# Projecting three K/Q/V tiles and one gate tile in every step, with all engine queues laid out anew

## The chip, the cores and the metric

The kernel runs on one core of a Trainium2 chip. The metric is device time in microseconds (us) of one execution. The engines are called PE (TensorE, matrix products), DVE (VectorE), ACT (ScalarE), POOL (GpSimd) and SP (SyncE, which here issues the DMAs). PEld is PE's loading of weights, which runs beside its products. Each engine works through its own queue in the order in which the program was written.

## What is computed

The input `x` has 8 sequences of 512 rows of 256 columns. Three layers follow one another, each added to the stream: half a gated feed-forward, an attention layer with a gated delta rule, and half a feed-forward again. The middle one is the subject here (16 heads of 128):

```python
q = silu(conv(x @ Wq)); k = silu(conv(x @ Wk)) * D ** -0.5; v = silu(conv(x @ Wv))   # conv: 4 taps, causal
alpha = sigmoid(x @ Wa + ba); beta = sigmoid(x @ Wb + bb)
def step(St, inp):                       # one row after the other, per head
    err = St @ k_ - v_
    Sn = a_ * St - b_ * outer(err, k_)
    return Sn, Sn @ q_
o = layernorm(o) * ln_w + ln_b
g = sigmoid(x @ Wg)
return (o * g) @ Wo
```

## The kernel before

The attention layer treats 4 heads (U = 4) of one sequence at a time, which makes 4 head groups x 8 sequences = 32 units `n`, and cuts each into NC = 4 chunks of 128 rows: 128 chunks in all, and chunk `t` has `n, c = divmod(t, NC)`. For each chunk the recurrence is turned into matrix products: `gram_k` and `gram_q` on PE, a triangular inverse built up in six levels (`level_a` on PE, `level` on DVE, `level_b` on PE, `level` on ACT), then `first_solution`, `check_solution`, `residual`, `correction`, `corrected`, and from these the read-out (`read`) and the new state. The path to the new state is `corrected` (DVE L1698), `w_decayed` (ACT L2436), `w_high` (ACT L2445), `w_low` (POOL L1311), `update` (PE L3191 to L3193), `new_state` (DVE), and `state_k` of the next chunk reads it. In `update`, chunks with c = 3 are left out, and in `state_k` those with c = 0. The output is normed, turned, gated and multiplied with `wo16` (`output`, PE L3245).

Beside this the projections of the next unit are made. A projection tile is one head of one kind for 512 rows: `project(t, j, part)` makes it in three parts of two products of 512 columns (PE L3274) in bank `j % 2`. A K, Q or V tile is then taken by `acc` (ACT L2359), by three `tap`s (DVE L1749) and by `silu` (ACT L2369); a gate tile is taken by `gate` (ACT L2383) and `one` (ACT L2392), with nothing on DVE. A unit needs 4 tiles of each kind. Before, step `t` of a unit projects the four tiles of one kind: K at c = 0, Q at c = 1, V at c = 2, the gate at c = 3.

The order of the work is a table: each engine has a function `step(s)` that names, in order, what it does in step `s` and for which chunk, and loops over it (PE from 7 to STEPS - 9); ahead of and behind the loop the calls are written out one by one, mixed with the feed-forward layers. An operation waits only for semaphores, but all behind it in its queue wait with it.

The weights of a head group are held once. At each of the three changes of head group SP reloads them (`load_pairs`, L1156): K, Q, V, gate, and `wo16` at `WO_PLACE`. SP's `step(s)` is `load_cum(s + 1)`, `load_decay(s + 3)`, `turn_k(s + 3)`, `load_pairs(s)`; `turn_k(t)` (L1136) waits until ACT's `key_high` and POOL's `key_low` (L1338) of chunk `t` are through.

Of the kernel before, what the change touches and what calls it, by code (L numbers as in the profile page):

```python
# [13 lines left out]
B, S, H = 8, 512, 256  # L14
# [23 lines left out]
KR = 3  # L38
HL = MT
PER_TURN = 3  # L40
WO_PLACE = KINDS + 2
# [936 lines left out]
def attention_phase(ctx, nc, y_out, stream, z16, kit, mem, bank, first, scratch, w):  # L978
# [9 lines left out]
    def units(b):  # L988
# [28 lines left out]
    tiles = [f"{k}{j}" for k in ("pj", "acc", "tap", "conv", "silu", "gate") for j in range(U)]  # L1017
# [3 lines left out]
        dve="scan at mix y0 y1 res w z mv out " + " ".join(f"{k}{j}" for k in ("tap", "conv") for j in range(U)),  # L1021
        act="rhs16 w16 ends wd t0 lev0 lev1 on oa oh kh qh one "
            + " ".join(f"{k}{j}" for k in ("acc", "silu", "gate") for j in range(U)),
# [64 lines left out]
    def tile_done(t, j):  # L1088

        if t % NC == NC - 1:  # L1090
            return m[f"act_gate{j}"], t // NC + 1
        return m[f"dve_conv{j}"], nk(t) + 1
# [11 lines left out]
    def _(sp):  # L1104
# [34 lines left out]
        def load_pairs(s):  # L1139

            group, place = divmod(s - NC * (B - 1) + 2, NC * B)
# [5 lines left out]
            if kind < KINDS - 1:  # L1147
                for j in range(U):
                    sp.wait_ge(m[f"pe_pj{j}"], NC * (B * group - 1) + kind + 1)
            else:  # L1150
                need(sp, m["pe_wo"], NC * B * group)
# [6 lines left out]
        def step(s):  # L1158
            load_cum(s + 1)
            load_decay(s + 3)  # L1160
            turn_k(s + 3)
            load_pairs(s)

        def load_last(s):

            if s == NC * (SEQ - 5) - 2:
# [6 lines left out]
                for dst, name in ((gs, "gate_scale"), (us, "up_scale")):  # L1173
                    sp.dma_start(dst[:, :], w[name].rearrange("(m p) -> p m", p=P),
                                 allow_slow_non_contiguous=True).then_inc(f["dma_small"], 16)

# [17 lines left out]
        save_part(19)  # L1194
        load_decay(1)
        load_cum(1)
        store_rows(5)
        turn_k(0)
        load_decay(2)
        store_rows(6)  # L1200
        store_rows(7)
        turn_k(1)
        turn_k(2)
        load_decay(3)
        turn_k(3)
        for s in range(1, STEPS):
            step(s)
            load_last(s)
        sp.wait_ge(m["pool_og"], NC * (SEQ - 1))
        sp.dma_start(hds, w["down_scale"].rearrange("(o n) -> o n", o=1).broadcast_to([P, H]))\  # L1210
            .then_inc(f["dma_scale"], 16)
# [7 lines left out]
    def _(pool):  # L1219
# [56 lines left out]
        def scaled_k(t):  # L1276
# [5 lines left out]
            if c == 1:  # L1282
                for j in range(U):
                    pool.wait_ge(m[f"act_silu{j}"], 3 * n + 1)
# [6 lines left out]
        def scaled_q(t):  # L1291
# [4 lines left out]
            if c == 1:  # L1296
                for j in range(U):
                    pool.wait_ge(m[f"act_silu{j}"], 3 * n + 2)
            if t == 1:
                pool.wait_ge(ready["down"], MT * B)  # L1300
            need(pool, m["pe_o"], t)
# [11 lines left out]
        def state(t):  # L1313

            if not known(t) or not 0 < t % NC < NC - 1:
                return
            pool.wait_ge(m["dve_z"], nk(t))
# [49 lines left out]
        def step(s):  # L1367
            query_low(s - 1)
            low(s - 4)
            w_low(s - 3)  # L1370
            scaled_k(s - 2)
            root(s - 3)
            key_low(s)
            system_low(s - 1)
            scaled_q(s - 2)
            state(s - 2)
            strengths(s + 1)
            gated(s - 3)
            system16(s)
            first_inverse(s)  # L1380
# [45 lines left out]
        first_low(5, 0)  # L1426
        first_root(1, 4)
# [8 lines left out]
        strengths(0)  # L1436
# [11 lines left out]
        strengths(1)  # L1448
        first_low(7, 3)
        first_low(7, 4)  # L1450
        first_low(7, 5)
        key_low(0)
        first_added(7)
        system16(0)
        first_inverse(0)
        first_root(1, 7)
        query_low(0)
        scaled_k(1)
        query_low(1)
        system_low(0)  # L1460
        key_low(1)
        system16(1)
        first_inverse(1)
        strengths(2)
        system_low(1)
        key_low(2)
        strengths(3)
        query_low(2)
        system16(2)
        first_inverse(2)  # L1470
        w_low(0)
        scaled_q(1)
        query_low(3)
        root(0)
        state(1)
        key_low(3)
        scaled_k(2)
        system_low(2)
        system16(3)
        first_inverse(3)  # L1480
        w_low(1)
        gated(0)
        strengths(4)
        root(1)
        low(0)
        scaled_q(2)
        system_low(3)
        key_low(4)
        strengths(5)
        gated(1)  # L1490
        system16(4)
        first_inverse(4)
        state(2)
        for s in range(5, STEPS - 8):
            step(s)
        query_low(STEPS - 9)
        scaled_k(STEPS - 10)
        w_low(STEPS - 11)
        low(STEPS - 12)
        root(STEPS - 11)  # L1500
        strengths(STEPS - 7)
        key_low(STEPS - 8)
        scaled_q(STEPS - 10)
        state(STEPS - 10)
        system_low(STEPS - 9)
        system16(STEPS - 8)
        first_inverse(STEPS - 8)
        system_low(STEPS - 8)
        gated(STEPS - 11)
        w_low(STEPS - 10)  # L1510
        query_low(STEPS - 8)
        low(STEPS - 11)
        root(STEPS - 10)
        scaled_k(STEPS - 9)
        key_low(STEPS - 7)
        scaled_q(STEPS - 9)
        system16(STEPS - 7)
        strengths(STEPS - 6)
        first_inverse(STEPS - 7)
        gated(STEPS - 10)  # L1520
        query_low(STEPS - 7)
        root(STEPS - 9)
        low(STEPS - 10)
        system_low(STEPS - 7)
        key_low(STEPS - 6)
# [4 lines left out]
        query_low(STEPS - 6)  # L1530
        w_low(STEPS - 8)
        root(STEPS - 8)
        low(STEPS - 9)
        scaled_k(STEPS - 7)
        system_low(STEPS - 6)
        scaled_q(STEPS - 7)
        key_low(STEPS - 5)
        root2(0)
        state(STEPS - 7)
        gated(STEPS - 8)  # L1540
        query_low(STEPS - 5)
        strengths(STEPS - 4)
        system16(STEPS - 5)
        first_inverse(STEPS - 5)
        w_low(STEPS - 7)
        root(STEPS - 7)
        low(STEPS - 8)
        scaled_k(STEPS - 6)
        scaled_q(STEPS - 6)
        state(STEPS - 6)  # L1550
        key_low(STEPS - 4)
        system_low(STEPS - 5)
        gated(STEPS - 7)
        strengths(STEPS - 3)
        query_low(STEPS - 4)
        system16(STEPS - 4)
        first_inverse(STEPS - 4)
        w_low(STEPS - 6)
        low(STEPS - 7)
        system_low(STEPS - 4)  # L1560
        query_low(STEPS - 3)
        root(STEPS - 6)
        scaled_k(STEPS - 5)
        strengths(STEPS - 2)
        key_low(STEPS - 3)
        scaled_q(STEPS - 5)
        gated(STEPS - 6)
        system16(STEPS - 3)
        first_inverse(STEPS - 3)
        key_low(STEPS - 2)  # L1570
        low(STEPS - 6)
        root(STEPS - 5)
        root2(1)
        system_low(STEPS - 3)
        query_low(STEPS - 2)
        gated(STEPS - 5)
        system16(STEPS - 2)
# [2532 lines left out]
```

## Time and profile before

| | |
|---|---|
| median of 3 runs | 2321.43 us (2321.21 to 2322.35) |
| span of the profiled execution | 2320.9 us |
| busy share PE, PEld, DVE, ACT, POOL | 96%, 72%, 86%, 88%, 87% |
| PE products | 25520 |
| chain that ended last, by engine | PE 74%, DVE 5%, POOL 4%, ACT 3% |

A time for the profiled execution beside its span is not given; the span is 0.5 us under the median. How to read it: busy is the time in which an engine had an instruction under way. The ends of PE's products are modelled and overlap, so for PE the distance from one start to the next says more than the length of one. The rest of the readings is in the rows below; windows and timelines are in us from the start of the span.

### The profile page before, as it was taken

Reading aid. Unit: us, or ns where it says so; the run is one execution under the profiler, and the core shown is the slowest. Engines: PE = TensorE matmul, PEld = TensorE weight load, DVE = VectorE, ACT = ScalarE, POOL = GpSimd, SP = SyncE. Lnnn points to the kernel's source line nnn. Section 1 sums busy time; section 2 is a strip of 40 time slices with the busy share of each in tenths; the row PEclk is TensorE's granted clock in tenths of the full one; section 3 lists DMA queues with packets and bytes.
Section 4 is the critical chain, followed back from the end, with each engine's and each line's share of the span. In section 5 each row is a group of like instructions: output and inputs, shape, how many; then the busy total and the mean of one; then the engine's idle time right before and its main releaser. Section 6 shows DMA issues by size and latency. Waiting matters only on the chain.

```text
span 2320.9 us, 66735 instructions
## 1 busy us (share of the span) xinstructions
PE 2229.9 (96%) x25520; PEld 1660.0 (72%) x25520; DVE 1986.9 (86%) x4283; ACT 2048.7 (88%) x4148; POOL 2020.6 (87%) x2159
## 2 busy tenths in 40 slices
PE   4999999999999899999998999999999999999999
PEld 2555677777777677777776777777767777777765
DVE  8889888889888788888898988888888888888644
ACT  3886899999999899999998999999989999988765
POOL 4875789999999799999998999999998999989875
PEclk8999999999999999999999999999999999999999
DMA  5342122222222122222222211222322231222001
GB/s 140 120 154 70 45 47 47 47 42 44 43 75 56 47 47 48 48 47 48 52 68 53 46 43 44 48 48 47 81 50 43 47 67 41 46 47 47 13 28 46
DMA packets 174236, 128.93 MB, mean 56 GB/s; under 512 B 122848, under 2 KB 135136, under 8 KB 173792
## 3 DMA queue, kind: packets, MB, share of 16 engines
q1 hardware_dynamic: 173920, 124.66, 23.4%
q8 instruction: 205, 3.36, 0.6%
q14 instruction: 111, 0.91, 0.1%
HBM read 85.69 MB, written 13.77 MB: 43 GB/s over the span
## 4 chain that ended last, share of the span: by engine, by line
PE 74%; DVE 5%; POOL 4%; ACT 3%; issue 1%; DMA 0%; SPq 0%; ACTq 0%; POOLq 0%
PE bank L3274 24%; PE bank L3245 7%; PE bank L3098 4%; PE bank L3138 4%; PE bank L3208 3%; PE bank L3343 3%; PE bank L3209 3%; PE bank L3112 3%; DVE k_rows L1749 3%; PE bank L3110 3%; PE bank L3222 2%; PE bank L3036 2%; PE bank L3038 2%; PE bank L3037 2%; PE bank L3381 2%; PE bank L3128 2%
## 5 line engine op out<-in xcount | busy, mean ns | idle before, releaser
L1749 DVE SCALAR_TENSOR_TENSOR k_rows<-bank,k_prm,k_rows 128x509 f32<-128x509 f32 (+2 forms) x1152 | 841.4, 738 | 9.1 <-ACT k_rows L2359 4.5
L3274 PE MATMUL bank<-k_z,k_kqv 128*128 128x512 f16 x2304 | 645.1, 379 | 18.9 <-DVE k_rows L1749 18.6
L2468 ACT ACTIVATE k_wide<-bank 128x512 f16<-128x512 f32 x640 | 374.2, 596 | 43.2 <-PE bank L3112 39.6
L1681 DVE TENSOR_TENSOR k_y<-bank,k_masks 128x256 f16<-128x256 f32 x768 | 315.5, 414 | 71.2 <-PE bank L3098 70.4
L2359 ACT ACTIVATE k_rows<-bank,k_prm 128x512 f32<-128x512 f32 x384 | 297.9, 776 | 28.1 <-PE bank L3274 26.6
L3098 PEld LDWEIGHTS bank<-k_wide 128*128 128x128 f16 x3072 | 154.7, 97 | 152.7 <-ACT k_wide L2468 72.6
L3112 PE MATMUL bank<-k_wide,k_y 128*128 128x64 f16 x3072 | 257.2, 193 | 0.8 <-DVE k_y L1681 0.8
L3110 PE MATMUL bank<-k_y,k_wide 128*128 128x64 f16 x2560 | 236.4, 193 | 5.2 <-DVE k_y L1681 4.9
L1251 POOL TENSOR_TENSOR k_wide<-k_solve,k_ident 128x512 f16<-128x512 f32 x128 | 163.9, 1281 | 83.9 <-DVE k_solve L1660 81.3
L3274 PEld LDWEIGHTS bank<-k_z,k_kqv 128*128 128x128 f16 x2304 | 176.5, 98 | 79.0 <-DVE k_rows L1749 21.8
L3110 PEld LDWEIGHTS bank<-k_y,k_wide 128*128 128x128 f16 x2560 | 191.9, 98 | 56.6 <-DVE k_y L1681 39.9
L2369 ACT ACTIVATE k_rows<-k_rows 128x512 f32<-128x512 f32 x384 | 229.4, 624 | 0.8 <-DVE k_rows L1749 0.8
L3112 PEld LDWEIGHTS bank<-k_wide,k_y 128*128 128x128 f16 x3072 | 203.5, 98 | 22.0 <-DVE k_y L1681 0.9
L3274 PE MATMUL bank<-k_z,k_gate 128*128 128x512 f16 x768 | 214.6, 379 | 0.0
L3245 PE MATMUL bank<-k_wo,k_solve 128*128 128x256 f16 x1536 | 192.5, 276 | 16.4 <-DMA k_wo<-weight_pairs 16.4
L3098 PE MATMUL bank<-k_wide 128*128 128x64 f16 x3072 | 200.4, 193 | 5.2 <-ACT k_wide L2468 3.3
L2492 ACT ACTIVATE k_narrow<-bank,a_shift,a_rstd 128x128 f32<-128x128 f32 x512 | 192.1, 459 | 2.5 <-POOL a_shift L1330 2.5
L1357 POOL TENSOR_TENSOR k_narrow<-k_narrow,k_rows 128x512 f32<-128x512 f32 x128 | 163.5, 1277 | 34.5 <-ACT k_narrow L2502 33.8
L3209 PE MATMUL bank<-k_solve,k_wide 128*128 128x128 f32 x1024 | 184.9, 277 | 1.8 <-DVE k_solve L1698 1.7
L3245 PEld LDWEIGHTS bank<-k_wo,k_solve 128*128 128x128 f16 x1536 | 149.2, 99 | 34.9 <-DMA k_wo<-weight_pairs 17.0
L1718 DVE BATCH_NORM_STATS2 a_bn<-bank 128x6 f32<-128x128 f32 x512 | 112.9, 282 | 67.3 <-PE bank L3209 67.2
L1651 DVE TENSOR_TENSOR_SCAN a_prod<-a_decay,k_diag 128x516 f32<-128x516 f32 x128 | 158.5, 1238 | 0.5 <-issue 0.2
(176 smaller groups left out, 6857.8 us busy)
## 6 DMA issues: line engine op xcount, KB each, us to landing
a_decay<-decay_rows SPq DMA_DIRECT2D x128, 258.0 KB, 4.3
k_solve<-cumulative_rows SPq DMA_DIRECT2D x96, 258.0 KB, 4.0
weight_pairs<-k_wide SPq DMA_DIRECT2D x15, 512.0 KB, 3.0
k_kqv<-weight_pairs SPq DMA_DIRECT2D x9, 512.0 KB, 4.0
stream<-in_L_attn_x SPq DMA_DIRECT2D x8, 512.0 KB, 7.5
out<-stream SPq DMA_DIRECT2D x7, 512.0 KB, 2.9
k_rows<-in_L_attn_Wk SPq DMA_DIRECT2D x4, 512.0 KB, 4.6
k_rows<-in_L_attn_Wq SPq DMA_DIRECT2D x4, 512.0 KB, 5.1
```

What stands on the lines that cost most here:

```text
L1681: nc.vector.tensor_tensor(even(y16[:, j], mb), bank[LEV[par]][:, 0:U * C // 2].rearrange("p (u b m) -> p u b m", u=U, m=mb), masks[:, j].r ...
L1749: nc.vector.scalar_tensor_tensor(out=dst[:, d:S], in0=bank[PJ[j % 2]][:, 0:S - d], scalar=prm[:, i, U * (n // B) + j, TAPS - 1 - d:TAPS - ...
L2359: nc.scalar.activation((kb, qb, vb)[i][:, n % 2, j], bank[PJ[j % 2]][:, :], ACT.Identity, bias=prm[:, i, h, TAPS:], scale=prm[:, i, h, TAP ...
L2369: nc.scalar.activation(dst, dst, ACT.Silu).then_inc(m[f"act_silu{j}"], 1)
L2468: nc.scalar.activation(both, bank[LEV[par]][:, :].rearrange("p (two b m) -> p two b m", two=2, m=mb), ACT.Copy).then_inc(m[f"act_lev{par}" ...
L2492: ins = nc.scalar.activation(on[:, u], bank[OUT][:, u * D:(u + 1) * D], ACT.Identity, bias=shift[:, u:u + 1], scale=rstd[:, u:u + 1])
L3098: mm = pe.matmul(at_half(LEV[par], 0, u), am16[:, par, u], halves(t16[par][:, u], mb, 0), start=True, stop=True)
L3110: pe.matmul(at_half(LEV[par], 0, u), tt16[par][:, u], halves(y16[:, j, u], mb, 0), start=True, stop=True)
L3112: mm = pe.matmul(at_half(LEV[par], half, u), y16[:, j, u], halves(tt16[par][:, u], mb, 1), start=True, stop=True)
L3209: mm = pe.matmul(units(OUT)[:, u], mix[:, t % 2, u], wv[:, u], start=not c, stop=True)
L3245: mm = pe.matmul(bank[SUM][:, 0:H], o[:, u], wo16[:, wh, u], start=(u == 0 and wh == 0 and o is oh), stop=(u == U - 1 and wh == 1))
L3274: mm = pe.matmul(bank[PJ[j % 2]][:, :], wt, z16[:, zh, k, cols], start=(x == 0), stop=(x == 5))
```

## The change

Every step projects three tiles from the row K0 K1 K2 K3 Q0 ... V3 (`tile_of`) and one gate tile. The work of a unit stays the same in kind and count. The tiles of a unit are made in its four steps, but K is complete only with the first tile of the second step, Q with the second of the third, V with the last of the fourth. Those who read K, Q or V wait for all tiles of the kind (`wait_tiles`), and projection runs up to three steps ahead of the chunk, where before it was two. Every engine's `step(s)` and the lists at both ends are written anew; the loops now run over s = 9 to STEPS - 15.

```diff
+PER = KINDS - 2
-WO_PLACE = KINDS + 2
+WO_PLACE = KINDS + 3
...
+    def tile_of(t, j):
+
+        n, c = divmod(t, NC)
+        kind, u = divmod(PER * c + j, U)
+        return n, kind, u
+
+    def wait_tiles(eng, name, n, kind):
+
+        for j in range(PER):
+            done = [c for c in range(NC) if PER * c + j < U * (kind + 1)]
+            eng.wait_ge(m[f"{name}{j}"], NC * n + done[-1] + 1)
...
-            group, place = divmod(s - NC * (B - 1) + 2, NC * B)
+            group, place = divmod(s - NC * (B - 1) + 4, NC * B)
...
         def step(s):
+            turn_k(s + 2)
             load_cum(s + 1)
             load_decay(s + 3)
-            turn_k(s + 3)
             load_pairs(s)
...
         def step(s):
-            project(s + 1, 2, 2)
             level_b(s - 1, 0)
-            update(s - 3)
...
+            update(s - 2)
             first_inverse(s)
-            project(s + 2, 2, 0)
-            gram_q(s)
-            level_a(s, 0)
-            project(s + 2, 2, 1)
-            level_a(s - 1, 4)
+            level_a(s - 1, 4)
+            project(s + 3, 2, 2)
+            v_turned(s - 1)
+            state_k(s - 1)
+            level_b(s - 1, 4)
+            level_a(s, 0)
+            output(s - 3)
+            level_a(s - 1, 5)
```

On SP, at the first change of head group (step 32), before. `k_wo16` is the output weight of the group, `a_kt16` what `turn_k` writes, `cumulative_rows` and `decay_rows` the loads of `load_cum` and `load_decay`:

```order
L1126 DMA k_solve<-cumulative_rows 128x516
L1115 DMA a_decay<-decay_rows 128x516
L1126 DMA k_solve<-cumulative_rows 128x516
L1115 DMA a_decay<-decay_rows 128x516
L1136 DMA_TRANSPOSE a_kt16<-a_k16 128x8x128
L1156 DMA k_wo16<-weight_pairs 128x2048
L1126 DMA k_solve<-cumulative_rows 128x516
```

and now:

```order
L1148 DMA_TRANSPOSE a_kt16<-a_k16 128x8x128
L1138 DMA k_solve<-cumulative_rows 128x516
L1127 DMA a_decay<-decay_rows 128x516
L1170 DMA k_wo16<-weight_pairs 128x2048
L1138 DMA k_solve<-cumulative_rows 128x516
L1127 DMA a_decay<-decay_rows 128x516
L1148 DMA_TRANSPOSE a_kt16<-a_k16 128x8x128
```

The load of `k_wo16` stood behind `turn_k(36)`; it now stands in step 32, behind `load_decay(35)`, and the next transposition comes after it.

On DVE, before, a stretch of a step in which the gate is projected (`k_rows` are the taps, `k_y` the levels, `a_mv` and `a_bn` the statistics, `a_prod` the scan of `decays`, `stream` the output):

```order
L1726 BN_AGGR a_mv<-a_bn 128x2 x4
L1681 TENSOR_TENSOR k_y<-bank,k_masks 128x128x2
L1670 TENSOR_TENSOR k_wide<-bank,a_prod 128x512
L1681 TENSOR_TENSOR k_y<-bank,k_masks 128x8x32
L1651 SCALAR_TENSOR_TENSOR a_prod<-a_decay,k_diag 128x516
L1681 TENSOR_TENSOR k_y<-bank,k_masks 128x4x64
L1681 TENSOR_TENSOR k_y<-bank,k_masks 128x64x4
L1734 SCALAR_TENSOR_TENSOR stream<-bank,stream 128x256
L1681 TENSOR_TENSOR k_y<-bank,k_masks 128x32x8
L1691 TENSOR_TENSOR k_solve<-bank,k_solve 128x512
```

and now the same stretch of any step:

```order
L1909 BN_AGGR a_mv<-a_bn 128x2 x4
L1932 SCALAR_TENSOR_TENSOR k_rows<-bank,k_prm,k_rows 128x510
L1864 TENSOR_TENSOR k_y<-bank,k_masks 128x8x32
L1932 SCALAR_TENSOR_TENSOR k_rows<-bank,k_prm,k_rows 128x509
L1853 TENSOR_TENSOR k_wide<-bank,a_prod 128x512
L1864 TENSOR_TENSOR k_y<-bank,k_masks 128x128x2
L1932 SCALAR_TENSOR_TENSOR k_rows<-bank,k_prm,k_rows 128x511
L1864 TENSOR_TENSOR k_y<-bank,k_masks 128x4x64
L1932 SCALAR_TENSOR_TENSOR k_rows<-bank,k_prm,k_rows 128x510
L1917 SCALAR_TENSOR_TENSOR stream<-bank,stream 128x256
```

Before, three of a unit's four steps had twelve taps each and the gate step none (a stretch of it is shown); now each step has nine.

On POOL, one step before (`k_solve,k_ident` is `system16`, `k_wide<-k_wide` is `w_low`, `a_k` is `key_low`, `a_q` is `query_low`, the four small ones on `a_var` to `a_shift` are `root`):

```order
L1251 TENSOR_TENSOR k_wide<-k_solve,k_ident 128x512
L1263 TENSOR_TENSOR k_wide<-k_wide,k_mask0t 128x512
L1347 TENSOR_TENSOR a_q<-k_rows,a_q 128x512
L1364 TENSOR_TENSOR k_solve<-k_narrow,k_solve 128x512
L1311 TENSOR_TENSOR k_wide<-k_wide 128x512
L1288 TENSOR_TENSOR k_narrow<-k_rows,k_solve 128x512
L1325 TENSOR_TENSOR a_var<-a_mv,k_epsd 128x4
```

and now:

```order
L1318 TENSOR_TENSOR k_wide<-k_solve,k_ident 128x512
L1330 TENSOR_TENSOR k_wide<-k_wide,k_mask0t 128x512
L1377 TENSOR_TENSOR k_wide<-k_wide 128x512
L1354 TENSOR_TENSOR k_narrow<-k_rows,k_solve 128x512
L1431 TENSOR_TENSOR k_solve<-k_narrow,k_solve 128x512
L1392 TENSOR_TENSOR a_var<-a_mv,k_epsd 128x4
```

`w_low` moved up by two places, to right behind `system16` and `first_inverse`; `query_low` went to the end of the step.

## Rows read from the trace of the kernel before

**Rows 1.** Windows: length, busy us (x) of PE, PEld, DVE, ACT, POOL, clock; one unit.

```profile
1004.12:1019.69 15.57, 15.57 (x193) 12.09 (x192) 15.53 (x35) 14.92 (x31) 15.30 (x17) 1.00 0.26 52
1019.69:1033.74 14.05, 14.05 (x173) 11.01 (x170) 11.32 (x27) 12.64 (x26) 12.75 (x14) 1.00 0.16 40
1033.74:1048.74 15.00, 14.45 (x187) 10.68 (x186) 11.89 (x29) 14.51 (x32) 13.13 (x14) 1.00 0.26 54
...
1004.12:1064.24 60.12, 59.57 (x741) 45.95 (x740) 54.21 (x121) 57.18 (x118) 56.40 (x60) 1.00 0.21 46
```

**Rows 2.** Timeline of PE inside that unit: start us, length us, what.

```profile
1021.62 1.47 PE L3245 MATMUL bank<-k_wo,k_solve 128*128 128x256 f16 x12
1022.93 0.28 PE L3112 MATMUL bank<-k_wide,k_y 128*128 128x64 f16 x4
...
1023.75 0.59 PE L3274 MATMUL bank<-k_z,k_gate 128*128 128x512 f16 x2
1024.18 0.28 PE L3098 MATMUL bank<-k_wide 128*128 128x64 f16 x4
1024.30 0.39 PE L3160 MATMUL bank<-k_solve,k_wide 128*128 128x128 f16 x4
1024.52 1.03 PE L3274 MATMUL bank<-k_z,k_gate 128*128 128x512 f16 x4
...
1028.81 0.39 PE L3208 MATMUL bank<-k_narrow 128*128 128x128 f32 x2
1029.03 0.39 PE L3209 MATMUL bank<-k_solve,k_wide 128*128 128x128 f32 x2
```

**Rows 3.** Timeline of PE: its longest stop inside the unit.

```profile
1043.70 0.40 PE L3085 MATMUL bank<-k_ident,k_wide 128*128 128x128 f16 x4
1044.64 0.60 PE L3274 MATMUL bank<-k_z,k_kqv 128*128 128x512 f16 x2 [0.55 <-DVE k_rows L1749]
```

**Rows 4.** Timeline of DVE at that stop.

```profile
1041.61 0.68 DVE L1698 TENSOR_TENSOR k_solve<-k_solve,bank 128x512 f32<-128x512 f16 x1
...
1043.19 1.40 DVE L1749 SCALAR_TENSOR_TENSOR k_rows<-bank,k_prm,k_rows 128x511 f32<-128x511 f32 x2
```

**Rows 5.** Timeline of PE at the first change of head group.

```profile
741.74 1.47 PE L3245 MATMUL bank<-k_wo,k_solve 128*128 128x256 f16 x12
...
763.01 2.74 PE L3245 MATMUL bank<-k_wo,k_solve 128*128 128x256 f16 x12 [5.72 <-DMA k_wo<-weight_pairs]
```

**Rows 6.** Timeline of all engines there: POOL's `key_low(36)` and SP's queue.

```profile
756.39 1.15 POOL L1338 TENSOR_TENSOR a_k<-k_rows,a_k 128x512 f16<-128x512 f32 x1
...
757.61 1.24 SPq L1136 DMA_TRANSPOSE a_kt<-a_k  x1
...
758.94 0.52 SPq L1156 DMA_DIRECT2D k_wo<-weight_pairs  x1
```

**Rows 7.** Windows: the three units with a change of group, and the clock behind one.

```profile
755.20:823.80 68.60, 62.23 (x742) 47.57 (x740) 54.69 (x121) 57.50 (x119) 56.58 (x60) 0.95 0.20 48
1244.60:1312.30 67.70, 61.62 (x741) 47.35 (x740) 54.55 (x120) 57.48 (x118) 56.45 (x60) 0.95 0.22 49
1733.40:1800.70 67.30, 61.41 (x742) 47.18 (x740) 54.61 (x120) 57.49 (x118) 56.49 (x60) 0.95 0.23 49
...
765.00:775.00 10.00, 10.00 (x109) 7.97 (x108) 7.95 (x14) 7.92 (x16) 4.79 (x5) 0.84 0.02 8
```

**Rows 8.** Timeline of ACT: `w_decayed` and `w_high` of one chunk.

```profile
1014.37 1.26 ACT L2436 ACTIVATE k_wide<-k_solve,a_ends 128x128 f32<-128x128 f32 x4
1015.66 0.63 ACT L2445 ACTIVATE k_wide<-k_wide 128x512 f16<-128x512 f32 x1
```

**Rows 9.** Lines of POOL in that unit: busy us, mean ns; idle before, releaser.

```profile
L1251 POOL TENSOR_TENSOR k_wide<-k_solve,k_ident 128x512 f16<-128x512 f32 x4 | 5.1, 1283 | 2.5 <-DVE k_solve L1660 2.4
...
L1311 POOL TENSOR_TENSOR k_wide<-k_wide 128x512 f16<-128x512 f32 x3 | 3.5, 1166 | 0.0
```

**Rows 10.** Windows: the first eight chunks, and the last ones.

```profile
199.40:334.20 134.80, 124.61 (x1371) 87.90 (x1369) 120.31 (x242) 112.95 (x227) 101.63 (x106) 1.00 0.19 40
2041.20:2200.00 158.80, 150.11 (x1727) 111.84 (x1725) 122.90 (x287) 135.29 (x283) 135.98 (x154) 1.00 0.18 36
```

More of the change, by code:

```diff
@@ L1503, in _ @@
[L1503 to L1507, printed above, removed]
+        w_low(2)
+        scaled_q(3)
+        root(2)
+        low(1)
+        query_low(5)
+        system_low(4)
+        key_low(5)
+        gated(2)
+        system16(5)
+        low(2)
+        first_inverse(5)
+        scaled_k(5)
+        system_low(5)
+        root(3)
+        key_low(6)
+        query_low(6)
+        strengths(6)
+        gated(3)
@@ new lines, in _ @@
+        low(3)
+        system16(6)
+        first_inverse(6)
+        w_low(4)
+        key_low(7)
+        query_low(7)
+        root(4)
+        scaled_q(5)
+        strengths(7)
+        system_low(6)
+        strengths(8)
+        state(5)
+        gated(4)
+        system16(7)
+        first_inverse(7)
+        w_low(5)
+        scaled_k(6)
+        low(4)
+        root(5)
+        key_low(8)
+        system_low(7)
+        state(6)
+        scaled_q(6)
+        gated(5)
+        strengths(9)
@@ new lines, in _ @@
+        tap(10, 1, 1)
+        new_state(5)
+        aggregated(5)
+        level(7, 0)
+        tap(10, 1, 2)
+        level(6, 5)
+        tap(10, 1, 3)
+        tap(10, 2, 1)
+        tap(10, 2, 2)
+        output(4)
+        level(7, 1)
+        tap(10, 2, 3)
+        decays(8)
+        for s in range(9, STEPS - 14):
+            step(s)
+        residual(STEPS - 17)
+        level(STEPS - 16, 2)
+        system(STEPS - 15)
+        corrected(STEPS - 17)
+        tap(STEPS - 12, 0, 1)
+        tap(STEPS - 12, 0, 2)
@@ new lines, in _ @@
+        acc(9, 1)
+        key_high(7)
+        query_high(7)
+        first_inverse(6)
+        level(5, 3)
+        silu(8, 1)
+        row_ends(6)
+        silu(8, 0)
+        silu(9, 0)
+        acc(9, 2)
+        level(6, 0)
+        level(5, 4)
+        normed(4)
+        level(6, 1)
+        right_side(5)
+        level(5, 5)
+        gate(9)
+        first_solution(5)
+        level(6, 2)
+        one(8)
+        affine(4)
+        silu(8, 2)
+        acc(10, 0)
+        level(6, 3)
+        w_decayed(5)
@@ new lines, in _ @@
+        high(4)
+        w_high(5)
+        acc(10, 1)
+        silu(9, 2)
+        silu(9, 1)
+        silu(10, 0)
+        first_inverse(7)
+        key_high(8)
+        level(6, 4)
+        acc(10, 2)
+        right_side(6)
+        level(7, 0)
+        normed(5)
+        level(6, 5)
+        affine(5)
+        first_solution(6)
+        silu(10, 1)
+        level(7, 1)
+        gate(10)
+        query_high(8)
+        acc(11, 0)
+        level(7, 2)
+        high(5)
+        w_decayed(6)
+        w_high(6)
```

2867 lines of the change are left out of this document (1812 added, 1055 removed).

## The prediction, made before the changed kernel was run

> **What bounds the kernel now.** I read the windows of one unit first (four steps, one sequence of one head group), because 28 such units lie between 334.2 and 2041.2 us and, apart from the three in which the head group changes, repeat to 0.3 us. A unit takes 60.12 us, and PE is busy for 59.57 of them [rows 1]. DVE, ACT and POOL have 54.2, 57.2 and 56.4 us of work in it. The steps differ: DVE is full in the first (15.53 of 15.57 us) and idle for a fifth in the two after it (11.32 of 14.05, 11.89 of 15.00), where taps are missing because a gate was projected [rows 1].
>
> PE's busy time says little, since its products overlap, so I price PE by distances from start to start. Two products of 512 columns take 1024.18 - 1023.75 = 0.43 us, four of 64 take 0.12, four of 128 take 0.22, twelve of 256 take 1.31, and two fp32 products of 128 take 0.22 [rows 2]. A unit has, by the code, 96 products of 512, 272 of 64, 212 of 128, 48 of 256 and 112 in fp32, which is 740 (the window has 741 with its edges [rows 1]). That makes 20.6 + 8.0 + 11.8 + 5.2 + 12.5 = 58.1 us, with the finer digits of the starts. So PE stands for about 2.0 us of 60.1, and 2.0 us a unit, 56 us over 28 units, is all that any order of the queues can win in the middle of the kernel. The longest stop is that of a projection waiting for a tap to free its bank: PE's products before it start at 1043.70 and last 0.40, it starts at 1044.64, a stop of 0.55 to 0.7 us [rows 3], while DVE is in taps that were piled up behind the gate step [rows 4]. The other 1.3 us are many waits of 0.1 to 0.4 us.
>
> Beside the steady units three are long: 68.60, 67.70 and 67.30 us where 60.12 is the rule [rows 7], 23.2 us in all. Both multiplications with `wo16` show why: the last of the old group starts at 741.74 and lasts 1.47, so the buffer is free at 743.2, but the next starts at 763.01, after 5.72 us of waiting for the DMA [rows 5]. SP issued that load at 758.94. It had stood behind `turn_k(36)`, issued at 757.61, when POOL's `key_low(36)` of 756.39 + 1.15 was through [rows 6]. The load was thus 15.7 us late through its place in the queue, and PE was then at a granted clock of 0.84 over the next 10 us [rows 7], so the stop of 5.7 cost 7.2 to 8.5.
>
> **The change, part by part.**
>
> *Work.* Products, taps, copies and DMAs are the same in number, so no term.
>
> *The load of `wo16`.* It now follows `load_decay(35)`, which waits for the scan of chunk 34, and its own wait, for the output of chunk 31. In the new PE step `output` is the last but one entry, both for chunk 31 and, one step later, for chunk 32. Between them lies a whole PE step less the output itself, some 14 us; the load needs 763.01 - 758.94 = 4.1 us from issue to use [rows 5, 6]. So it is hidden with 9 us to spare, and the half clock behind the stop goes too: -23.2 us. What stands behind it on SP is `load_cum(34)` and `load_decay(36)`, wanted a step later; the weights of K, Q, V and the gate start within a step and a half after the last use of the old ones and come, by the same 4.1 us, 5 us or more ahead of the first use of the new. What is late next at this place I do not see, so bounds for this term are -23.2 and, if the load slips behind something I misplace, -10.
>
> *The steady unit.* Nine taps in every step in place of 12, 12, 12 and 0 give DVE 54.2/4 = 13.6 us of work in a step of 58.1/4 = 14.5. The wait of 0.7 for a tap [rows 3] goes. The rest is decided by whether the new queues fit. I laid the new PE step out by the distances of rows 2. It has 15.2 us of work when nothing is left out, 13.6 and 14.3 in the two steps that lack `update` and `state_k`, or half of `read`. The tight place is new: `update` used to be three steps after its chunk and is now in the step of `correction`. From the start of `correction` PE has 5.4 us of other work until `update`. The chain beside it is `correction` 0.4, `corrected` 0.68 [rows 4], `w_decayed` 1.26, `w_high` 0.63 [rows 8], `w_low` 1.17 [rows 9], together 4.1, and about 0.3 for hand-overs. This fits with 0.9 to spare if each engine stands at it.
>
> POOL does not always. Its unit is 56.4 us [rows 1], and of that all four operations that a unit leaves out (`w_low`, `scaled_k`, `scaled_q`, and a `state`) fall in one step. The step with all in it is (56.4 + 5.5)/4 = 15.5 us, longer than PE's 15.2. From the moment at which `system` gives POOL the first work of a step (6.2 us into PE's) two full steps and 3.6 us more pass until the third `w_low` is out: 34.6 us. PE wants it after 14.3 + 15.2 + 4.4 = 33.9. So PE waits about 0.7 us a unit there. ACT has 57.2/4 = 14.3 us a step and stands, by the same layout, at `first_solution` and at the second and third level within 0.1 us of when PE wants them; from such edges I take 0.2 to 0.4 a unit, as the waits of today cost 1.3 with less crowding on PE's side. Sum: 58.1 + 0.7 + 0.4 = 59.2 us, a gain of 0.9 a unit and 25 us over 28. Bounds: 0.4 of waits (58.5, -45 us) and today's 2.0 (60.1, 0).
>
> *Both ends.* In the first eight chunks PE is busy for 124.6 of 134.8 us, in the last ones for 150.1 of 158.8 [rows 10], so neither end can give more than 10. Since projection runs further ahead, DVE has up to four tiles, 12 taps of 0.70 (1.40 for two [rows 4]), more to do before the loop starts, in a stretch in which it is busy for 120.3 of 134.8 us [rows 10]; it has them less at the end, where DVE does not bind. Bounds -6 and +8, and I take +2, as part of it falls into waits that are there anyway.
>
> *A rule weighed.* PE's products are under way for 59.57 of 60.12 us of the unit and its weight loads for 45.95, or 76% [rows 1]. The Trainium skill (Perfetto Trace Analysis, Identifying the Most-Contended Engine) holds matmul busy time to be no good measure of how near PE is to its limit and asks for the share of weight loading (with flops) instead. By that PE would have a quarter of its time free, and this is the first rival below. The distances of rows 2 decide against it for me.
>
> **The sum.** Profiled span 2320.9, 0.5 under the median of 2321.43. Against the median: 2321.4 - 23.2 - 25 + 2 = 2275 us.
>
> **The rivals.**
>
> *PE is not the bound.* If PE could run closer than its starts show, the next limit would be ACT at 57.2 us a unit [rows 1]: 28 x (60.1 - 57.2) = 81 in place of 25, and the time would be 2219. Against it: 512 columns in 0.215 us leave nothing between two products, at whichever share weights are loading. Chance 0.02.
>
> *The queues fit almost entirely.* The slack of DVE and of ACT takes up the 0.7 of POOL, since a wait once paid shifts PE for good; 58.5 us a unit, -45 in place of -25: 2255. For it: DVE has 0.9 us free in every step now. Chance 0.2.
>
> *The taps go, other waits come.* POOL and ACT, at 94 and 95% of a unit [rows 1], make new waits as large as the ones that vanish; the unit stays at 60.1 and only the group changes gain: 2321.4 - 23 + 2 = 2300. For it: POOL's step is longer than PE's in three of four. Chance 0.2.
>
> *Slower: the state path no longer fits in a step.* If in front of `corrected`, `w_decayed` and `w_low` each queue still holds one other operation (0.7, 0.6 and 1.2 us), the chain is 4.4 + 2.5 = 6.9 against 5.4, and PE waits 1.5 us in each of three steps: 58.1 + 4.5 + 0.4 = 63.0 a unit, +81 - 23 + 2 = 2381. It is slower than before from a wait of 0.9 us per `update` on, (60.1 + 23/28 - 58.1)/3. Against it: the new POOL queue has `w_low` right behind the two operations that start the inverse, and ACT has `w_decayed` right behind a level that ends at about the same time. Chance 0.05.
>
> **How the numbers follow.** My forecast of 2275 has 0.53 (2262 to 2290). The fitting queues (2255) 0.2, the stay of the unit (2300) 0.2, slower 0.05, PE not the bound 0.02. The range of 8 in 10 leaves out the slow case, the one without PE's bound and the outer halves of the two neighbours: 2253 to 2302. Faster by over 0.2% (4.6 us, about what a measurement can tell here from no change) is all but the slow case and a little: 0.92; within it 0.03; slower 0.05.
>
> **What would show it.** In the profile after: three units with a change of group as long as the others, and no PE product waiting for a DMA. The clock granted at 1.00 from about 60 us to the end. A unit of 59.2 us, with the stop behind the tap gone and `update` as the line at which PE waits most, released by `w_low` on POOL. DVE equally busy in all four steps, at nine taps. If the unit is under 58.8 my reading of POOL's lag was wrong; if it is 60 or more, look whether ACT or POOL never stands still. If the first eight chunks take over 143 us, the further lead of the projection was dearer than I took it. A wait at `wo16` that is still there would make the largest sure term wrong.

## The result: 0.3% slower, where 2% faster was forecast

| | before | changed |
|---|---|---|
| median of 6 runs | 2321.42 us | 2329.68 us (2328.52 to 2330.13) |
| ratio | | 1.0033, 95% interval 1.0021 to 1.0044 |
| span of the profiled execution | 2320.9 us | 2327.4 us |
| one unit (4 steps), undisturbed | 60.12 us | 61.46 us |
| a unit with a change of head group | 67.3 to 68.6 us | 61.46 us |

The first lines of the page of the changed kernel. POOL's busy time has grown most, by 2.9%: 2078.2 us where it was 2020.6. DVE's has grown by 1.3%, those of PE and ACT have fallen.

```profile
span 2327.4 us, 66772 instructions
## 1 busy us (share of the span) xinstructions
PE 2209.8 (95%) x25520; PEld 1665.2 (72%) x25520; DVE 2011.9 (86%) x4283; ACT 2042.2 (88%) x4148; POOL 2078.2 (89%) x2159
...
## 4 chain that ended last, share of the span: by engine, by line
POOL 41%; PE 31%; issue 13%; ACT 9%; DVE 5%; DMA 0%; SPq 0%; POOLq 0%; ACTq 0%; DVEq 0%
```

The chain that ended last was 74% PE and 4% POOL before, and is 41% POOL now. The windows of one unit (columns as in rows 1), which answer to [rows 1], show it step by step:

```profile
1017.39:1033.60 16.21, 15.35 (x195) 12.17 (x193) 13.92 (x32) 14.79 (x32) 15.97 (x17) 1.00 0.24 51
1033.60:1047.42 13.82, 13.82 (x175) 10.65 (x173) 13.12 (x31) 12.80 (x27) 11.44 (x13) 1.00 0.19 42
1047.42:1062.62 15.20, 14.58 (x185) 11.25 (x184) 13.91 (x32) 14.57 (x32) 14.73 (x15) 1.00 0.25 53
1062.62:1078.85 16.23, 15.35 (x195) 12.17 (x193) 13.92 (x32) 14.78 (x31) 15.99 (x17) 1.00 0.15 34
1017.39:1078.85 61.46, 59.11 (x743) 46.24 (x741) 54.87 (x121) 56.94 (x119) 58.14 (x60) 1.00 0.21 45
```

DVE's load is level, as the change wants it: 13.9, 13.1, 13.9, 13.9 us. But in the two steps with every operation in them POOL is busy for 15.97 of 16.21 and 15.99 of 16.23 us. The waits of that unit (engine and line, for whom: us, times, longest) name the place:

```profile
DVE k_narrow L1891 <- PE bank L3777: 3.2, 2, 1.6
...
PE bank L3775 <- POOL k_wide L1377: 2.3, 3, 0.9
POOL k_narrow L1424 <- ACT k_narrow L2875: 1.9, 2, 1.7
```

PE stands at `update` (L3775) and waits for `w_low` (POOL L1377). From start to start, above what the products need, that is 1.02, 0.69 and 1.04 us in the three steps with an `update`. The stop behind the tap [rows 3] is gone, as forecast, and so is the wait for `wo16`.

POOL's operations are the same in number, and its unit has grown from 56.4 to 58.1 us of busy time. Two lines have grown, by 3.3 us together, and one, `a_shift` of `root`, has shrunk by 1.4 (lines of POOL in the same unit; busy us, mean ns; idle before):

```profile
L1424 POOL TENSOR_TENSOR k_narrow<-k_narrow,k_rows 128x512 f32<-128x512 f32 x4 | 6.5, 1628 | 1.9 <-ACT k_narrow L2875 1.9
...
L1385 POOL TENSOR_TENSOR k_narrow<-k_narrow,k_solve 128x512 f32<-128x512 f32 x2 | 4.0, 2006 | 0.0
...
L1397 POOL TENSOR_TENSOR a_shift<-a_nmean,a_rstd 128x4 f32<-128x4 f32 x4 | 0.8, 202 | 0.3
```

`state` (L1385) takes 2006 ns where the same operation took 1055 before, and `gated` (L1424) 1628 on average where it was 1278. `a_shift` takes 202 ns where it took 561 before, of which more below. The timeline of DVE and POOL at a step's end shows what is beside it:

```profile
1016.30 1.16 POOL L1405 TENSOR_TENSOR a_k<-k_rows,a_k 128x512 f16<-128x512 f32 x1
...
1017.36 1.22 DVE L1834 TENSOR_TENSOR_SCAN a_prod<-a_decay,k_diag 128x516 f32<-128x516 f32 x1
1017.42 2.00 POOL L1385 TENSOR_TENSOR k_narrow<-k_narrow,k_solve 128x512 f32<-128x512 f32 x1
1019.05 0.69 DVE L1874 TENSOR_TENSOR k_solve<-bank,k_solve 128x512 f16<-128x512 f32 x1 [0.47 <-PE bank L3756]
1019.39 1.27 POOL L1424 TENSOR_TENSOR k_narrow<-k_narrow,k_rows 128x512 f32<-128x512 f32 x1
```

DVE's scan starts 0.06 us ahead of `state`, and `state` lasts as long as it needs and 0.95 us more, most of the scan's 1.22. The other three scans of the unit fall on `gated` (1.94 and 2.03 us) and again on `state` (2.01). In the kernel before, the same scan stood beside POOL's four small operations of `root` (two of the four steps of the unit, and the line of `a_shift`):

```profile
1019.40 1.01 POOL L1328 TENSOR_TENSOR a_rstd<-a_var,k_nhalf 128x4 f32<-128x4 f32 x1
1019.69 1.22 DVE L1651 TENSOR_TENSOR_SCAN a_prod<-a_decay,k_diag 128x516 f32<-128x516 f32 x1
1020.49 0.41 POOL L1330 TENSOR_TENSOR a_shift<-a_nmean,a_rstd 128x4 f32<-128x4 f32 x1
...
1033.74 1.22 DVE L1651 TENSOR_TENSOR_SCAN a_prod<-a_decay,k_diag 128x516 f32<-128x516 f32 x1
1033.80 1.16 POOL L1330 TENSOR_TENSOR a_shift<-a_nmean,a_rstd 128x4 f32<-128x4 f32 x1
...
L1330 POOL TENSOR_TENSOR a_shift<-a_nmean,a_rstd 128x4 f32<-128x4 f32 x4 | 2.2, 561 | 0.3
```

So the scan had a price on POOL before as well: `a_shift`, which takes 0.20 us by itself, took 0.33, 0.41, 1.16 and 0.33 us in the unit, a loss of 1.4 us. The change made of this a loss of 3.3 us, and put it into a stretch in which PE ends up waiting.

Where the time went, by spans of the two profiled executions:

| stretch | before | changed | difference |
|---|---|---|---|
| start to the scan of chunk 8 | 334.2 | 341.0 | +6.8 |
| chunks 8 to 112 (26 units) | 1586.8 | 1598.4 | +11.6 |
| chunk 112 to the end | 399.9 | 388.1 | -11.9 |
| sum | 2320.9 | 2327.4 | +6.5 |

The middle holds both large terms: -23.2 us from the three changes of head group and 26 x 1.34 = +34.8 us from the units. The first and the last stretch do not hold the same work: PE has 2388 products before the scan of chunk 8 where it had 2313, and 3902 behind that of chunk 112 where it had 3968. So part of the +6.8 and of the -11.9 is work that is done earlier, and what the ends gave is their sum, -5.1.

### The profile page after: what moved, and what is told of

Its sections match the earlier page's. It is cut to its first block, busy times and chain, and to the rows that moved or that the text cites. A ratio compares the mean times of both kernels' runs of the same rounds, so it can differ in the third digit from the quotient of the medians.

```text
span 2327.4 us, 66772 instructions
## 1 busy us (share of the span) xinstructions
PE 2209.8 (95%) x25520; PEld 1665.2 (72%) x25520; DVE 2011.9 (86%) x4283; ACT 2042.2 (88%) x4148; POOL 2078.2 (89%) x2159
## 4 chain that ended last, share of the span: by engine, by line
POOL 41%; PE 31%; issue 13%; ACT 9%; DVE 5%; DMA 0%; SPq 0%; POOLq 0%; ACTq 0%; DVEq 0%
PE bank L3862 7%; POOL k_wide L1318 4%; POOL k_narrow L1385 4%; POOL k_wide L1377 4%; POOL k_narrow L1424 4%; PE bank L3931 3%; POOL a_q L1414 3%; POOL k_narrow L1368 3%; POOL a_k L1405 3%; POOL k_narrow L1354 3%; POOL k_solve L1431 3%; POOL a_rstd L1395 3%; POOL k_diag L1303 2%; PE bank L3829 2%; PE bank L831 2%
## 5 line engine op out<-in xcount | busy, mean ns | idle before, releaser
L1932 DVE SCALAR_TENSOR_TENSOR k_rows<-bank,k_prm,k_rows 128x511 f32<-128x511 f32 (+2 forms) x1152 | 850.1, 740 | 10.2 <-ACT k_rows L2732 4.4
L3862 PE MATMUL bank<-k_z,k_kqv 128*128 128x512 f16 x2304 | 634.0, 380 | 5.6 <-DVE k_rows L1932 4.1
L2841 ACT ACTIVATE k_wide<-bank 128x512 f16<-128x512 f32 x640 | 383.6, 600 | 83.0 <-PE bank L3697 82.4
L3697 PE MATMUL bank<-k_wide,k_y 128*128 128x64 f16 x3072 | 271.1, 193 | 0.1
L1424 POOL TENSOR_TENSOR k_narrow<-k_narrow,k_rows 128x512 f32<-128x512 f32 x128 | 204.3, 1596 | 54.2 <-ACT k_narrow L2875 54.0
L3695 PE MATMUL bank<-k_y,k_wide 128*128 128x64 f16 x2560 | 236.1, 193 | 0.9 <-DVE k_y L1864 0.7
L3683 PEld LDWEIGHTS bank<-k_wide 128*128 128x128 f16 x3072 | 169.6, 97 | 90.2 <-ACT k_wide L2841 74.0
L3683 PE MATMUL bank<-k_wide 128*128 128x64 f16 x3072 | 214.7, 193 | 5.0 <-ACT k_wide L2841 2.1
L3695 PEld LDWEIGHTS bank<-k_y,k_wide 128*128 128x128 f16 x2560 | 191.0, 98 | 25.6 <-DVE k_y L1864 8.7
L3862 PE MATMUL bank<-k_z,k_gate 128*128 128x512 f16 x768 | 207.3, 378 | 0.0
L1405 POOL TENSOR_TENSOR a_k<-k_rows,a_k 128x512 f16<-128x512 f32 x128 | 149.7, 1170 | 10.6 <-ACT a_k L2778 10.6
L1330 POOL TENSOR_TENSOR k_wide<-k_wide,k_mask0t 128x512 f16<-128x512 f16 x128 | 149.2, 1166 | 9.6
```

Of the source, the lines that this page charges most:

```text
L1424: nc.gpsimd.tensor_tensor(oa[:, :, :], oa[:, :, :], gb[:, n % 2, :, c * C:(c + 1) * C], ALU.mult).then_inc(m["pool_og"], 1)
L1932: nc.vector.scalar_tensor_tensor(out=dst[:, d:S], in0=bank[PJ[j % 2]][:, 0:S - d], scalar=prm[:, i, U * (n // B) + u, TAPS - 1 - d:TAPS - ...
L2841: nc.scalar.activation(both, bank[LEV[par]][:, :].rearrange("p (two b m) -> p two b m", two=2, m=mb), ACT.Copy).then_inc(m[f"act_lev{par}" ...
L3683: mm = pe.matmul(at_half(LEV[par], 0, u), am16[:, par, u], halves(t16[par][:, u], mb, 0), start=True, stop=True)
L3695: pe.matmul(at_half(LEV[par], 0, u), tt16[par][:, u], halves(y16[:, j, u], mb, 0), start=True, stop=True)
L3697: mm = pe.matmul(at_half(LEV[par], half, u), y16[:, j, u], halves(tt16[par][:, u], mb, 1), start=True, stop=True)
```

## The experiments

The theory was that the scan, an operation of DVE with two operands in SBUF (`decay` and `diag`), and a long POOL operation cannot read at the same time, and that one of them stands still until the other is done. Its rival was that POOL's new queue is too full whatever DVE does.

**e1, the scan taken away.** The changed kernel with

```diff
+            x = U * CX if t < 9 else 8
-            nc.vector.tensor_tensor_scan(prod[:, :], decay[:, :], diag[:, :, :].rearrange("p u x -> p (u x)"),
+            nc.vector.tensor_tensor_scan(prod[:, 0:x], decay[:, 0:x],
+                                         diag[:, :, :].rearrange("p u x -> p (u x)")[:, 0:x],
```

> The changed kernel, with the scan of `decays` cut to its first 8 columns from chunk 9 on (the decay products of those chunks are left as they were, so the values are not the reference's); every queue is as it was. Theory, port: in the changed order the scan of DVE, which reads two SBUF operands, starts at the same moment as a long POOL operation (`state` or `gated`), and POOL stands still until the scan is done; `state` was 2.00 us where it was 1.05 before. Without the scan `state` and `gated` go back to 1.05 and 1.27 us, POOL's unit goes from 58.1 to about 55, PE's waits at `update` from 2.75 us a unit to 0.7 or less, the unit from 61.46 to 59.3 (58.8 to 59.8) and the kernel from 2330 to about 2270. Rival, queue: POOL is simply too full in the new order and `gated` waits for `affine`; then `state` stays at 2.0, and the unit at 61.2 or more.

Measured: 2256.7 us, beside 2329.7 for the changed kernel and 2320.9 for the one before; that is 13 less than the 2270 expected. (e1, e2, e5 and e8 were executed once each. The kernel before, executed many times, lies between 2319.5 and 2322.7 us.) `state` and `gated` of e1 (lines of POOL, as above) and the windows of one unit:

```profile
L1424 POOL TENSOR_TENSOR k_narrow<-k_narrow,k_rows 128x512 f32<-128x512 f32 x4 | 5.1, 1274 | 1.9 <-ACT k_narrow L2877 1.9
L1385 POOL TENSOR_TENSOR k_narrow<-k_narrow,k_solve 128x512 f32<-128x512 f32 x2 | 2.1, 1050 | 0.0
```

```profile
1048.59:1107.42 58.83, 58.68 (x743) 46.17 (x741) 50.73 (x120) 56.26 (x119) 54.83 (x60) 1.00 0.29 65
```

The unit takes 58.83 us, 2.6 less, and the queues and the `affine` wait (1.9 us) are as they were. The new order is not too full, and the rival falls. But DVE also had 1.1 us less to do in each step, so one thing was left to tell apart.

**e5, DVE's time given back without the second operand.** As e1, and behind the short scan, from chunk 9 on:

```diff
+            if t >= 9:
+                for i in range(2):
+                    nc.vector.bn_stats(spare[:, i], decay[:, 0:512]).then_inc(m["dve_spare"], 1)
```

> As e1 (the changed kernel, scan cut to 8 columns from chunk 9 on, so the decay products are left out), but DVE gets the time back with two BN_STATS of 512 columns that read one SBUF operand and write a tile that nobody reads, about 0.6 us each. Theory, port: what counts is the second SBUF operand beside a POOL operation, not DVE's time; `state` stays at 1.05 and `gated` at 1.27 us and the unit within 0.5 us of e1's (58.9 to 59.5), the kernel 2257 to 2275. Rival, DVE time: e1 was faster because DVE had 1.1 us less in each step; then the unit goes back towards 61 and the kernel over 2300.

Measured: 2257.3 us, a unit of 58.86 (from one scan at 1004.21 to the fifth at 1063.07). The filler costs DVE its time, and `state` and `gated` stay short (lines of DVE and POOL in e5):

```profile
L1843 DVE BATCH_NORM_STATS2 a_spare<-a_decay 128x6 f32<-128x512 f32 x8 | 5.1, 677 | 0.0
L1386 POOL TENSOR_TENSOR k_narrow<-k_narrow,k_solve 128x512 f32<-128x512 f32 x2 | 2.1, 1044 | 0.0
L1425 POOL TENSOR_TENSOR k_narrow<-k_narrow,k_rows 128x512 f32<-128x512 f32 x4 | 5.1, 1274 | 1.9 <-ACT k_narrow L2883 1.9
```

It changes nothing. It was not DVE's time but the scan beside a POOL operation. Nor was it that the short scan's result comes sooner: in the changed kernel those who read the scan waited for it only twice in the whole run, 2.8 us together. PE's queue is the same in both kernels, so its starts can be laid side by side: of the 2.6 us by which a unit of the changed kernel is longer than one of e5, all (2.65) lie in front of `update`.

e5 takes away the second operand and the scan at once, so it does not tell which of them counts. The first 190 us of the kernel before do: there a DVE operation with a single SBUF operand (L516), and one with two that is no scan (L504), meet long POOL operations. By themselves the two take 0.43 and 1.22 us (timeline of DVE and POOL; the 3.49 us are two POOL operations):

```profile
39.90 1.16 POOL L327 TENSOR_TENSOR k_narrow<-k_narrow 128x512 f16<-128x512 f32 x1 [1.66 <-ACT k_narrow L657]
39.94 1.40 DVE L516 TENSOR_SCALAR k_rows<-k_rows 128x512 f32<-128x512 f32 x1
...
186.63 3.49 POOL L337 TENSOR_TENSOR stream<-stream,k_rows 128x512 f32<-128x512 f32 x2
186.80 2.19 DVE L504 SCALAR_TENSOR_TENSOR k_wide<-k_rows,k_wide 128x1024 f16<-128x1024 f32 x1
```

So it is not peculiar to the scan. And one SBUF operand does not keep every operation free: BN_STATS was not held up, this TENSOR_SCALAR was, by 0.97 us.

**e8, the same replacement in the kernel before.** The edit is that of e5.

> The kernel before with the same replacement as e5 (scan of 8 columns and two BN_STATS with one SBUF operand from chunk 9 on; the decay products are left out). Theory, port: in the order before, the scan met only the four small operations of `root`, so nothing much is to be won: the unit stays within 0.5 us of 60.12, the kernel within 15 us of 2321 (2306 to 2325). Rival: the port costs both kernels alike, and the unit falls by about 2 us as the changed kernel's did, to 58.2, the kernel to about 2265.

Measured: 2327.1 us, 5 more than the kernel before; a unit of 60.33 us. That is 2 us above the range expected and a unit within it. `a_shift` is back at 201 ns, so POOL has 1.4 us less to do in a unit, and nothing is won: in the kernel before POOL stood for 2.4 us a unit in front of `system16` and waited for DVE [rows 9], so it had that time to spare. The 72 us that the scan costs the changed kernel (2329.7 to 2257.3, of which 26 x 2.6 = 68 in the units) are the price of the place that it was moved to.

**e2, the scan moved off `root` in the kernel before.**

```diff
-            decays(s)
             tap(s + 1, 2, 1)
             level(s - 2, 5)
             tap(s + 1, 2, 2)
+            decays(s)
```

> The kernel before, with one call moved: on DVE `decays(s)` stands three entries later, behind `tap(s + 1, 2, 2)`, so that it no longer runs beside POOL's four small operations of `root` but beside `key_low` or `system_low`. Theory, port: one of the two engines now stands still for up to a microsecond in three or four steps of a unit; a POOL operation of 1.16 us is recorded as up to 2.1, or the scan of 1.22 is, and the unit goes from 60.12 to 61 to 63 us, the kernel to 2345 to 2400. Rival, queue: nothing waits for the scan at that place, so the unit stays within 0.3 us of 60.12 and the kernel within 10 us of 2321.

Measured: 2426.1 us, and a unit of 63.70 us: one call moved by three entries costs 105 us, more than the range I gave. The timeline of DVE and POOL in e2 shows both engines standing still in turn:

```profile
1027.77 1.16 POOL L1273 TENSOR_TENSOR k_wide<-k_solve,k_wide 128x512 f16<-128x512 f32 x1
1027.88 2.14 DVE L1651 TENSOR_TENSOR_SCAN a_prod<-a_decay,k_diag 128x516 f32<-128x516 f32 x1
1028.88 2.11 POOL L1302 TENSOR_TENSOR k_narrow<-k_rows,k_solve 128x512 f32<-128x512 f32 x1
...
1030.39 0.20 PE L3110 MATMUL bank<-k_y,k_wide 128*128 128x64 f16 x1 [1.15 <-DVE k_y L1681]
```

The scan starts 0.11 us behind a POOL operation and takes 2.14 us in place of 1.22; the POOL operation behind that one takes 2.11 in place of 1.18; and PE waits 1.15 us for the level that DVE has next. The POOL operation that was first goes through undisturbed.

Not all of the 3.6 us a unit is shown to be the collision. The scans of e2 take 1.58 us in the mean, which is 1.4 us more a unit on DVE. But the scan also no longer fills the time in which DVE waits for PE's half of a level: these waits are 4.5 us a unit, where they were 1.8. PE's loss is at `level_b` (3.3 us a unit, by its starts beside those of the kernel before). No run separates the two.

**e3, only the load of `wo16`, in the kernel before.**

```diff
-WO_PLACE = KINDS + 2
+WO_PLACE = KINDS + 1
```

> The kernel before, with WO_PLACE one step earlier (KINDS + 1): the load of the output weights of the next head group stands ahead of the transposition it stood behind. Theory: the three waits for it vanish with the half clock behind them, 23 us less, 2298 (2296 to 2302), and every unit takes 60.1. Rival: the load was late for another reason (the last use of the old weights), and 10 us or more of the 23 stay.

Measured: 2298.35 us, ratio 0.9903 (0.9887 to 0.992), 22.6 us less. The units stay at 60.11. The window over the first change of head group (columns as in rows 1) has a clock of 1.00 and no stop, where [rows 7] had 0.95:

```profile
750.00:820.00 70.00, 69.44 (x865) 53.26 (x863) 64.05 (x143) 66.50 (x138) 66.11 (x72) 1.00 0.20 44
```

This is the fastest kernel of the study that computes everything, 23 us under the one before and 31 under the changed one. In the changed kernel the same term works as forecast: its load is issued at 752.84, as the last product with the old weights ends, and the next product with them starts at 767.56.

```profile
752.84 0.32 SPq L1170 DMA_DIRECT2D k_wo<-weight_pairs  x1
```

**e4, e6, e7, e9: moving the scan back to `root` in the changed kernel.** These tried to keep the nine taps in every step and to lose the collision. e4, on DVE and ACT:

```diff
             aggregated(s - 3)
+            mixing(s - 1)
             new_state(s - 3)
             tap(s + 2, 1, 2)
             level(s - 2, 4)
+            decays(s)
             tap(s + 2, 1, 3)
-            mixing(s - 1)
...
             level(s - 1, 1)
-            decays(s)
...
             high(s - 3)
+            row_ends(s)
```

> The changed kernel, in whose loop DVE does `mixing(s - 1)` ahead of `new_state(s - 3)` and `decays(s)` behind `level(s - 2, 4)`, some 4.5 us earlier in the step, beside POOL's `root`; ACT's `row_ends(s)` stands behind `high(s - 3)`. Nothing else is touched. Theory, port: with the scan beside the small operations `state` is back at 1.05 us and `gated` at 1.27, PE's waits at `update` fall from 2.75 us a unit to about 0.7, the unit to 59.5 (59.0 to 60.2), the kernel to 2275 (2262 to 2295). Rival, queue: POOL is too full whatever DVE does, the unit stays at 61 or more, the kernel over 2318.

Measured: 2331.51 us, ratio 1.0047 (1.0032 to 1.0062), a unit of 61.44. Neither side was right. POOL was freed (`state` 1045 ns, `gated` 1271, its unit 56.84 us busy), and the time did not move: the scan now stands ahead of a level on DVE, and PE waits for that level. PE's waits of one unit in e4:

```profile
PE bank L3695 <- DVE k_y L1864: 0.7, 2, 0.5
PE bank L3722 <- DVE k_narrow L1893: 0.2, 1, 0.2
```

The wait for `w_low` is gone, waits for DVE's levels and (from start to start) 0.15 us at each fourth projection for a tap have come. Beside e5, whose PE queue is the same, PE's starts lose 1.5 us a unit at `level_b` (L3695), 0.7 at the projections and 0.4 at `state_k` (L3722), together the 2.6.

e9 put the levels first:

```diff
             new_state(s - 3)
-            tap(s + 2, 1, 2)
             level(s - 2, 4)
             decays(s)
-            tap(s + 2, 1, 3)
+            tap(s + 2, 1, 2)
             level(s - 1, 0)
+            tap(s + 2, 1, 3)
```

> e4 with DVE's order mended: behind `new_state(s - 3)` come `level(s - 2, 4)`, `decays(s)`, `tap(s + 2, 1, 2)`, `level(s - 1, 0)` and `tap(s + 2, 1, 3)`; so both levels come one tap (0.66 us) earlier than in e4, and the scan still stands beside POOL's `root`. In e4 PE lost some 0.9 us a unit at `level_b` waiting for the first level and 0.9 at projections waiting for taps. Theory, place on DVE: the waits for the first level go, those for taps stay; the unit goes from 61.44 to 60.5 (60.0 to 61.0) and the kernel from 2331 to 2305 (2291 to 2319), POOL stays free of collisions. Rival: another wait, at `residual` or `gated`, holds the loop, and the unit stays within 0.3 us of 61.4 (kernel 2323 or more).

Measured: 2359.44 us, ratio 1.0168 (1.0151 to 1.0185), a unit of 62.57. The levels came earlier and the taps later, and the projections that need the tap's bank waited up to 0.41 us; the output path slipped too (ACT's `normed` waited 9.4 us for `a_shift` over four units). The theory fell. The rival's kernel time (2323 or more) came, but not its unit, which did not stay at 61.4 and rose by 1.1 us.

e6 moved `root` behind `system_low` as well, with the scan behind `level(s - 1, 0)`:

```diff
-            root(s - 3)
             system_low(s - 1)
+            root(s - 3)
```

> The changed kernel again with the scan near `root`, but with `level(s - 1, 0)` and a tap ahead of it on DVE, and on POOL `root(s - 3)` one place later, behind `system_low(s - 1)`. In e4 POOL was free of the collision, but the scan pushed `level(s - 1, 0)` back by 1.1 us and PE waited for it and for taps. Theory: port and place both count; POOL's `state` at 1.05 and PE's wait for that level gone give a unit of 59.3 to 60.3 and a kernel of 2265 to 2300. Rival: `root` and `normed` one microsecond later stop ACT, or another wait takes over as in e4, and the unit stays above 61 (kernel over 2318).

Measured: 2386.13 us, ratio 1.0278 (1.0263 to 1.0294). In e6 ACT stood at `normed` for 13.4 us and POOL before `gated` for 22.4 us in 260 us. The rival held.

e7 moved the rest of the output path back with `root`:

```diff
-            normed(s - 2)
             level(s, 0)
             right_side(s - 1)
+            normed(s - 2)
...
-            out_turned(s - 3)
             level_a(s - 1, 1)
             project(s + 2, 3, 2)
             first_solution(s - 2)
+            out_turned(s - 3)
```

> As e6, with the path of the output moved back with `root`: `normed` on ACT behind `level(s, 0)` and `right_side`, `out_turned` on PE behind `first_solution`, `affine` on ACT behind `first_solution`. Theory: where e6 loses by ACT standing at `normed`, this one wins it back, unit 59.0 to 60.0, kernel 2260 to 2290. Rival: `affine` and with it POOL's `gated` come later, POOL stands before `gated` for more than the 1.9 us a unit of the changed kernel, and the unit is over 61.

Measured: 2463.42 us, ratio 1.0612 (1.0595 to 1.063). `affine` came later still and POOL stood before `gated` for 41.4 us in 260:

```profile
POOL k_narrow L1424 <- ACT k_narrow L2875: 41.4, 16, 5.1
```

The rival held again. A place for the scan that collides with nothing and delays neither levels nor taps was not found; e1 and e5 say that one would be worth some 70 us.

## Why the prediction was wrong

- **What bounds the kernel.** Right for before: PE at 58.1 us of products a unit. e1 comes to 58.83 with the same products, 0.7 above it, and no run came lower. e8 shows that the scan did not bind the kernel before.
- **The load of `wo16`, -23.2.** Right in cause and size: -22.6 alone in e3, and no such wait in the changed kernel.
- **The steady unit, 59.2 us, -25.** This is the step that failed: +34.8 us came in place of -23 (26 units). The layout of POOL's step, "two full steps and 3.6 us more pass until the third `w_low` is out: 34.6 us", took POOL's durations from before and assumed that they hold in any order. Two of the scans lie on `state` inside just that stretch, and each adds 0.95 us: in the trace it is 36.1 us long (1051.75 to 1087.83). The wait that I had at 0.7 a unit at `update` came out at 2.75: 0.7 + 2 x 0.95 = 2.6. Without the collision the estimate was even 0.4 too high (58.83 for 59.2).
- **"Products, taps, copies and DMAs are the same in number, so no term."** The number was the same and the time was not. In the new order an operation of DVE has another neighbour, and that is a term.
- **Both ends, +2.** Up to chunk 8 it is +6.8 and from chunk 112 on -11.9, which is -5.1 together, inside the bounds of -6 and +8 but with the other sign. The prediction let its middle go on to chunk 120; by that cut the end is -15.1 and both ends are -8.3, beyond the bound. Work moved from the end to the start explains part of each figure and not their sum; what does was not tested.
- **The rivals.** The one that ended slower named the place where PE in fact waits, and a wait of 0.9 us per `update` as the point from which the kernel is slower. Measured are 1.02, 0.69 and 1.04, 0.92 in the mean, and the kernel is slower by 0.3%. Its mechanism (entries queued in front) was not what happened, though. The signs I had listed for it were those I then saw: `update` as the line where PE waits most, released by `w_low`.
- **The rule on PE's busy time.** By it a quarter of PE's time would have been free. The runs do not bear this out: in e1 PE's weight loads are at 46.17 of 58.83 us, or 78%, and that unit is within 0.7 us of what the distances from start to start add up to.

What explains the miss is in the Trainium skill (SBUF — State Buffer, Who interferes with whom): a DVE instruction with two SBUF inputs contends with a GpSimd instruction that reads SBUF, since they share a read interface. It calls the shared ports an exclusive lock, and says that the order of issue decides who is blocked. The measured pairs agree: 1.05 to 2.00 us for a POOL operation that starts 0.06 us behind the scan, 1.22 to 2.14 us for a scan that starts 0.11 us behind a POOL operation, 1.22 to 2.19 for an operation with two operands that is no scan, and no delay with BN_STATS in e5. The TENSOR_SCALAR above, with one operand, was held up all the same. And a scan that starts 0.29 us into the power of `root` is not held up (last section), which an exclusive lock for the whole of an operation would not allow; there the measurement decides. The taps and levels read one operand from PSUM, and POOL's operations beside them keep their 1.16 us; of DVE's work in the loop it is the scan alone that matters.

## What to carry to other kernels

When an order of queues is laid out anew, a duration is not a constant of its instruction. Look in the trace for operations of one shape with two durations, list the DVE operations that read SBUF alone, those with two SBUF operands first, and look which POOL operation each falls beside, before and after. Then ask which queue can afford the loss: here one scan of 1.2 us a step cost POOL 1.4 us a unit at a place where it had time to spare, and 3.3 us at a place where PE waits for it, which made 2.6 us in a unit of 60. And look for single transfers that stand in a shared queue behind something they do not need: one constant for the place of one load was worth 23 us, more than the rewriting of all five queues.

## What the runs showed of the hardware that I had not expected

A small POOL operation does not keep the scan out for as long as it runs. In the kernel before, the power of four columns runs from 1019.40 for 1.01 us, the scan starts at 1019.69 inside it, and takes its usual 1.22 us. Where the scan starts 0.11 us behind a POOL operation of 512 columns, it takes 2.14.

The other way round being small is no help. `a_shift`, four columns as well, ends with the scan if it starts during it: it takes 0.41 us where it starts 0.80 us into the scan, and 1.16 us in place of 0.20 where it starts 0.06 us into it. That is a loss of 0.96, as large as that of a `state` of 512 columns (0.95). So what `root` spared the kernel was the stretching of the scan, and most often a late start of `a_shift`; on POOL it was no safe neighbour. A scan that waits in turn sets the next POOL operation back too, as in e2, where one meeting cost both engines about 0.9 us each.
